# Mixture-of-experts slots: rows gathered by an index made on chip, shared tiles four ahead and five behind

**Profile.** One profiled execution on the slowest core, in us unless ns is written; L12 is line 12 of the kernel. 1 busy time (PEld: TensorE's weight loads), 2 busy tenths in 40 slices (PEclk: granted clock), 3 DMA queues, 4 the chain that ended last, 5 costly groups with the idle time before them and its releaser, 6 DMA issues.

```text
span 312.5 us, 5530 instructions
## 1 busy us (share of the span) xinstructions
PE 275.5 (88%) x1785; PEld 252.4 (81%) x1786; DVE 163.1 (52%) x385; ACT 129.3 (41%) x241; POOL 81.1 (26%) x98
## 2 busy tenths in 40 slices
PE   2869899999988977899799999889999999999940
PEld 2768789898877866799699876689999999999820
DVE  0047785666767446953646298344333333443236
ACT  2124465579363106345524491034444444444300
POOL 9603000370002000004702788203222222322210
PEclk9979999999999779999979999999999999999995
DMA  6986219959614545920000312512222222220057
GB/s 184 203 202 221 53 37 340 395 220 318 144 37 64 194 72 98 287 72 0 2 0 15 109 68 86 76 45 73 80 71 66 62 67 62 67 74 14 0 168 276
DMA packets 46263, 36.09 MB, mean 115 GB/s; under 512 B 24707, under 2 KB 41828, under 8 KB 46229
## 3 DMA queue, kind: packets, MB, share of 16 engines
q1 hardware_dynamic: 41900, 24.45, 28.5%
q0 software_dynamic: 3280, 8.78, 8.7%
q10 hardware_dynamic: 1064, 2.62, 2.7%
HBM read 25.02 MB, written 12.42 MB: 120 GB/s over the span
## 4 chain that ended last, share of the span: by engine, by line
PE 59%; DMA 10%; DVE 9%; SPq 7%; POOL 7%; issue 5%; ACT 2%; POOLq 0%; DVEq 0%; ACTq 0%
PE ps L1573 15%; PE ps L1591 9%; PE ps L1485 8%; POOL slot_dram L597 7%; PE ps L1321 7%; SPq L438 4%; PE ps L1330 4%; PE ps L1581 3%; DMA wnat<-in_L_attn_p_w_dram 3%; DMA mix_dram<-ogr 2%; PE ps L1423 2%; PE ps L1286 2%; DVE hb L1207 2%; PE ps L1537 2%; DMA xs<-mix_dram 1%
## 5 line engine op out<-in xcount | busy, mean ns | idle before, releaser
L605 POOL DMA_INDIRECT y_dram<-sl_y,idx x25 | 24.6, 985 | 76.3 <-ACT sl_y L797 76.3
L1573 PE MATMUL ps<-w12h,sl_xTh 128*128 x100 | 34.3, 343 | 0.4 <-DVE sl_xTl L1148 0.4
L1181 DVE TENSOR_TENSOR sl_hTl<-ps,sl_hTh 128x384 fp32r<-128x384 f32 x25 | 14.0, 558 | 37.8 <-ACT sl_hTh L791 37.8
L1573 PE MATMUL ps<-w12l,sl_xTh 128*128 x100 | 32.2, 322 | 0.0
L1573 PE MATMUL ps<-w12h,sl_xTl 128*128 x100 | 32.1, 321 | 0.0
L797 ACT ACTIVATE sl_y<-ps,gate 128x256 f32<-128x256 f32 x25 | 11.8, 474 | 42.1 <-PE ps L1591 42.1
L597 POOL DMA_INDIRECT slot_dram<-xn,posu x18 | 22.4, 1245 | 20.6 <-DVE posu L1136 15.5
L1485 PE MATMUL ps<-x2Th,ws12h 128*128 128x384 f32 (+1 forms) x72 | 25.0, 347 | 2.5 <-DVE hsT L1052 2.3
L1556 PE MATMUL ps<-ws,hsT 128*128 128x256 f32 (+3 forms) x108 | 26.9, 394 | 0.0
L1556 PEld LDWEIGHTS ps<-ws,hsT 128*128 128x128 f32 (+3 forms) x108 | 18.8, 187 | 7.3 <-issue 5.3
L1485 PE MATMUL ps<-x2Th,ws12l 128*128 128x384 f32 (+1 forms) x72 | 24.4, 338 | 0.0
(11 more groups left out here) (235 smaller groups left out, 696.8 us busy)
## 6 DMA issues: line engine op xcount, KB each, us to landing
w<-in_L_ffn_W_dram SPq DMA_DIRECT2D x16, 352.0 KB, 8.2
slot_dram<-empty POOLq DMA_DIRECT2D x1, 3250.0 KB, 13.0
sl_x<-slot_dram SPq DMA_DIRECT2D x25, 128.0 KB, 2.1
w<-in_L_ffn_W_dram SPq DMA_DIRECT2D x8, 256.0 KB, 4.1
ws<-in_L_ffn_Ws_dram SPq DMA_DIRECT2D x2, 704.0 KB, 5.1
hb<-h_dram SPq DMA_DIRECT2D x1, 1024.0 KB
mix_dram<-og SPq DMA_DIRECT2D x8, 128.0 KB
xs<-mix_dram SPq DMA_DIRECT2D x8, 128.0 KB, 2.0
```

The costliest lines, as they stand in the source:

```text
L605: pool.indirect_dma_start(out=y_dram, out_offset=bass.IndirectOffsetOnAxis(ap=idx[:, s:s + 1], axis=0), in_=sl_y[:, s % 2, :], in_offset=N ...
L1181: dve.tensor_tensor(sl_hTl[:, j, :], ps[:, 4 * j + 2, 0:KH * P], sl_hTh[:, j, :], ALU.subtract).then_inc(sl_hl, 1)
L1573: ins = pe.matmul(ps[:, 4 * j + n, 0:H], x[:, j, k * P:(k + 1) * P], w[:, at12], start=(k == 0 and w is w12hf and x is sl_xTh), stop=(k == ...
```

**Timings so far.**

| | before |
|---|---|
| time, median of 3 | 314.15 us (313.36 to 315.56) |
| profiled execution: time, span | 314.29 us, 312.5 us |
| TensorE busy (PE) | 275.5 us, 88% |
| VectorE busy (DVE) | 163.1 us, 52% |
| ScalarE busy (ACT) | 129.3 us, 41% |
| GpSimd busy (POOL) | 81.1 us, 26% |
| DMA moved | 36.09 MB |

**Task.**

```python
h = tok(x)                                  # 8x64 image patches -> 256 channels, plus positions
h = concat([h, txt], axis=1)                # 8 x 141 tokens, T = 1128 rows
h = h + attn(layernorm(h))                  # 16 heads of 16; linear attention with gates, then a projection
xf = layernorm(h)
router = xf @ Wg; top_logits, idx = top_k(router, 2)        # 8 experts, two for each token
w = zeros(T, 8).at[rows, idx].add(softmax(top_logits))
y = einsum('eth,ehc,te->tc', silu(xf @ W1) * (xf @ W2), W3, w)   # hidden 352 for each expert
out = h + y + (silu(xf @ Ws1) * (xf @ Ws2)) @ Ws3                # shared expert, hidden 704
```

**Modification.**

- The scatter to `slot_dram`, its zeroing (3250 KB), the slot loads and the loads of the tails are gone. The normalised rows are written twice, in order, to `xn_dram`; each slot is gathered from it by an indirect DMA on GpSimd's queue, which also keeps the scatter of each slot's result.
- The index and the gates of the slots are made on chip. VectorE compares positions with slot borders and builds 18 one-hot tiles `pick`; 18 matmuls (`select`, 128 x 50) sum (row number, gate) into the slots.
- Shared down tiles: four ahead of the slots, five behind. For the last two tiles TensorE adds the two rows of y in PSUM.
- Low parts of the expert weights: before the first slot up only 4 + 4 of VectorE's 13 are waited for; the rest follow, the last two in the first slot bodies. Three high parts move on ScalarE from among the shared ups to the end of attention. In `gpsimd`, the three low parts done there wait for all normalised tiles.
- In attention, `sums`, `spread` and `mixed` of a pair come sooner among the `layer2` and `project` pieces, and VectorE's pieces follow that order.

```diff
-    slot_dram = nc.dram_tensor("slot_dram", [SLOTS * P, ROW], F32, kind="Internal").ap()
+    xn_dram = nc.dram_tensor("xn_dram", [2 * T, C], F32, kind="Internal").ap()
...
-        xn2 = place("xn2", [P, TF, ROW], where=over)
+        at_xn2 = [over[0], over[0] + TF * C * 4]
+        xn2 = place("xn2", [P, TF, C], where=over)
+        pick = nc.alloc_sbuf_tensor_at("pick", [P, 2 * TF, P], F32, offset=at_xn2[0])
+        sl_xTh = place("sl_xTh", [P, 2, C], F32R, where=at_xn2)
+        sl_xTl = place("sl_xTl", [P, 2, C], F32R, where=at_xn2)
+        sl_y = place("sl_y", [P, 2, C], where=at_xn2)
+        sl_s = place("sl_s", [P, 2, H], where=at_xn2)
...
+        SUMS = 2 * P
...
-        DOWN = (6, 7, 4, 5)
-        BEFORE_SLOTS = 7
+        DOWN = (6, 7, 2, 3, 4, 5, 6, 0, 1)
+        ON_PE = (TF - 2, TF - 1)
+        BEFORE_SLOTS = 4
+        FIRST3 = 4
...
-            q.dma_start(yb[0:n, i, :], y_dram[2 * P * i:2 * (P * i + n), :].rearrange("(p k) c -> p (k c)", k=2)).then_inc(ld_y[i], 16)
+            rows = y_dram.rearrange("(k t) c -> t k c", k=2)[P * i:P * i + n]
+            q.dma_start(yb[0:n, i, :].rearrange("p (k c) -> p k c", k=2), rows).then_inc(ld_y[i], 16)
...
-            sp_.wait_ge(slot_out, 2 * TF * 16)
-            for s in range(2):
-                sp_.dma_start(sl_x[:, s, :], slot_dram[s * P:(s + 1) * P, 0:C]).then_inc(sl_ld[s], 16)
-            sp_.dma_start(tail[:, :, :], slot_dram[:, C:ROW].rearrange("(s p) c -> p s c", p=P)).then_inc(ld_tail, 16)
-            def slot_load(s, j):
-                sp_.wait_ge(sl_tx, s - 1)
-                sp_.dma_start(sl_x[:, j, :], slot_dram[bass.ds(s * P, P), 0:C]).then_inc(sl_ld[j], 16)
-            with sp_.Fori(1, SLOTS // 2) as i:
-                slot_load(2 * i, 0)
-                slot_load(2 * i + 1, 1)
-            slot_load(SLOTS - 1, 0)
...
+            for i0, i1 in ((0, EARLY), (EARLY, TF - 1)):
+                sp_.wait_ge(n2, i1)
+                for j in range(2):
+                    rows = xn_dram[j * T + i0 * P:j * T + i1 * P, :].rearrange("(i p) c -> p i c", p=P)
+                    sp_.dma_start(rows, xn2[:, i0:i1, :]).then_inc(xn_out, 16)
+            sp_.wait_ge(n2, TF)
+            for j in range(2):
+                sp_.dma_start(xn_dram[j * T + T - LAST:j * T + T, :], xn2[0:LAST, TF - 1, :]).then_inc(xn_out, 16)
...
-            pool.memset(empty[:, C:C + 1], NOBODY).then_inc(k_empty, 1)
-            pool.wait_ge(k_empty, 1)
-            pool.wait_ge(ld_we, 16 * 2 * E)
-            pool.dma_start(slot_dram.rearrange("(s p) c -> p s c", p=P),
-                           empty[:, :].unsqueeze(1).broadcast_to([P, SLOTS, ROW])).then_inc(slot_zero, 16)
...
+            pool.wait_ge(n2, TF)
             for e in POOL12:
                 low(w12, w12l, w12h, e, e)
 
-            pool.wait_ge(slot_zero, 16)
-            pool.wait_ge(rt_pos, 1)
-            for i in range(TF):
-                n = rows_of(i)
-                for j in range(2):
-                    pool.indirect_dma_start(
-                        out=slot_dram, out_offset=bass.IndirectOffsetOnAxis(ap=posu[0:n, j, i:i + 1], axis=0),
-                        in_=xn2[0:n, i, :], in_offset=None).then_inc(slot_out, 16)
-            pool.wait_ge(sl_g, 2)
+            def gather(s):
+                if s >= 2:
+                    pool.wait_ge(sl_tx, s - 1)
+                pool.indirect_dma_start(
+                    out=sl_x[:, s % 2, :], out_offset=None, in_=xn_dram,
+                    in_offset=bass.IndirectOffsetOnAxis(ap=idx[:, s:s + 1], axis=0),
+                    bounds_check=2 * T - 1, oob_is_err=False).then_inc(sl_ld[s % 2], 16)
+            pool.wait_ge(xn_out, 16 * 6)
+            pool.wait_ge(rt_idx, 1)
+            for s in range(4):
+                gather(s)
             for s in range(SLOTS):
+                if s + 4 < SLOTS:
+                    gather(s + 4)
                 pool.wait_ge(sl_yr, s + 1)
...
+            act.wait_ge(ld_we, 16 * 2 * E)
+            act.wait_ge(at_g, 3 * TI)
+            high12(0)
             act.wait_ge(at_o, 2 * TI)
             act.wait_ge(mix_out[B - 2], 32)
             act.wait_ge(mix_out[B - 1], 32)
             shared_high(1)
             mix_copy(TI - 1)
-            for i in range(4):
-                x2_copy(i)
+            x2_copy(0)
+            x2_copy(1)
+            high12(1)
+            x2_copy(2)
+            x2_copy(3)
             mix_copy(TI)
+            high12(2)
...
-                for v in nxt[0:2]:
+                for v in nxt[0:1]:
                     soft_in(v)
                 inverses(gp)
+                for v in nxt[1:2]:
+                    soft_in(v)
+                scaled(2 * gp)
+                scaled(2 * gp + 1)
+                for v in nxt[0:1]:
+                    soft_out(v)
                 for v in nxt[2:]:
                     soft_in(v)
-                for v in nxt[0:1]:
+                for v in nxt[1:2]:
                     soft_out(v)
-                scaled(2 * gp)
-                scaled(2 * gp + 1)
-                for v in nxt[1:]:
+                gate_mix(gp)
+                for v in nxt[2:]:
                     soft_out(v)
                 if nxt and gp >= 1:
                     stream(gp - 1)
-                gate_mix(gp)
...
-            dve.tensor_copy(posu[:, :, :], posf[:, :, :]).then_inc(rt_pos, 1)
             shared_h(KS + 7)
 
+            dve.wait_ge(k_late, LATE)
+            at_pos = posf[:, :, :].rearrange("p j t -> p (j t)")
+            def each(a, n):
+                return a.unsqueeze(2).broadcast_to([P, 2 * TF, n])
+            then(dve.tensor_tensor(reach[:, :, :], each(at_pos, SLOTS + 1),
+                                   slot_at[:, :].unsqueeze(1).broadcast_to([P, 2 * TF, SLOTS + 1]), ALU.is_ge))
+            then(dve.tensor_reduce(slot1[:, :], reach[:, :, :], AX_X, ALU.add))
+            then(dve.scalar_tensor_tensor(out=row_of[:, :], in0=slot1[:, :], scalar=-float(P), in1=at_pos, op0=ALU.mult, op1=ALU.add))
+            shared_h(KS + 8)
+            then(dve.tensor_tensor(inside[:, :, :], reach[:, :, 0:SLOTS], reach[:, :, 1:SLOTS + 1], ALU.subtract))
+            dve.tensor_tensor(what[:, :, 0, :], inside[:, :, :], each(row_y[:, :, :].rearrange("p j t -> p (j t)"), SLOTS),
+                              ALU.mult).then_inc(rt_pick, 1)
+            dve.tensor_tensor(what[:, :, 1, :], inside[:, :, :], each(odds[:, :, :].rearrange("p j t -> p (j t)"), SLOTS),
+                              ALU.mult).then_inc(rt_pick, 1)
+            def pick_rows(k):
+                dve.tensor_scalar(pick[:, k, :], row_no[:, :], row_of[:, k:k + 1], None, ALU.is_equal).then_inc(rt_pick, 1)
+            dve.wait_ge(xn_out, 16 * 6)
+            for k in range(4):
+                pick_rows(k)
+            shared_h(KS + 9)
+            for k in range(4, 10):
+                pick_rows(k)
+            shared_h(KS + 10)
+            for k in range(10, 16):
+                pick_rows(k)
+            assert KS + 12 == len(UPS)
+            shared_h(KS + 11)
+            for k in range(16, 2 * TF):
+                pick_rows(k)
             then(dve.tensor_tensor(cmps[:, :, :], upto[:, :].unsqueeze(1).broadcast_to([P, SLOTS, E]),
                                    slot_no[:, :].unsqueeze(2).broadcast_to([P, SLOTS, E]), ALU.is_le))
             then(dve.tensor_reduce(esl[:, :], cmps[:, :, :], AX_X, ALU.add))
             then(dve.tensor_scalar(esl[:, :], esl[:, :], float(E - 1), None, ALU.min))
             dve.tensor_copy(esu[:, :], esl[:, :]).then_inc(rt_done, 1)
-            for v in range(KS + 8, len(UPS)):
-                shared_h(v)
+            low12(3)
+            dve.wait_ge(rt_sum, 2 * TF)
+            then(dve.tensor_scalar(fetched[:, :], ps[:, 4, SUMS:SUMS + SLOTS], NOBODY, None, ALU.add))
+            dve.tensor_copy(idx[:, :], fetched[:, :]).then_inc(rt_idx, 1)
+            dve.tensor_copy(gate[:, :], ps[:, 4, SUMS + SLOTS:SUMS + 2 * SLOTS]).then_inc(rt_gate, 1)
             def x_low(s, j):
                 dve.wait_ge(sl_xh, s + 1)
                 dve.tensor_tensor(sl_xTl[:, j, :].rearrange("p (k c) -> p k c", k=KC), ps[:, 4 * j:4 * j + 2, 384:512],
                                   sl_xTh[:, j, :].rearrange("p (k c) -> p k c", k=KC), ALU.subtract).then_inc(sl_xl, 1)
 
-            def gates():
-                dve.wait_ge(ld_tail, 16)
-                dve.tensor_tensor(dg[:, :], tail[:, :, 1], tail[:, :, 2], ALU.subtract).then_inc(sl_d, 1)
-                dve.tensor_tensor(own[:, :], tail[:, :, 3], esl[:, :], ALU.is_equal).then_inc(sl_d, 1)
-                dve.tensor_scalar(twice[:, :], tail[:, :, 0], 2.0, 1.0, ALU.mult, ALU.add).then_inc(sl_d, 1)
-                dve.wait_ge(sl_d, 3)
-                dve.tensor_tensor(idx[:, :], twice[:, :], own[:, :], ALU.subtract).then_inc(sl_g, 1)
-                dve.tensor_tensor(dg[:, :], dg[:, :], own[:, :], ALU.mult).then_inc(sl_d, 1)
-                dve.wait_ge(sl_d, 4)
```

(177 more changed lines are left out.)

28 lines of the change are left out of this document (8 added, 20 removed).

**Predicted.** Where the change acts most, a chain of transfers (18 scatters, their landing, the tail load) was taken to bound the kernel, not TensorE. Terms -8 + 0.5 + 0.5 - 1.5 + 0.5 = -8 gave 306.2 us, range 302.5 to 311.0.

**Effect.** The edit saved 3.5% of the run time.

| | before | after |
|---|---|---|
| time, median of 4 | 313.75 us (311.8 to 315.56) | 302.25 us (300.49 to 303.32) |
| ratio, 95% interval | | 0.9651 (0.9595 to 0.9706) |
| profiled execution: time, span | 314.29, 312.5 us | 302.33, 300.6 us |

What follows compares the result with a forecast made beforehand.

Steps and rivals of the forecast that it cites:

- the largest term: Positions to first slot product: with the transfer chain gone, the first product comes at about 197 us, 8 us sooner.
- The four smaller terms: Low parts in first slot bodies +0.5 us, tail +0.5, attention -1.5, high parts delaying the shared ups +0.5.
- VectorE's low parts set the start: Before the first slot product: after the index at 182 us, low parts take 11.5 us, shared additions and slot pieces about 3.
- The rival: Slot loop: gather and scatter on GpSimd's queue stretch 25 slots by 0.4 us each; kernel 316 us; no separate chance given.
- the last two low parts, charged 0.5 us: First slot bodies: the last two low parts fit into VectorE's slack, costing about 0.5 us.
- The tail was charged 0.5 us: After the last slot's matmuls: 4.5 tiles take 11.8 us, about what was there already; with pair sums, 0.5 us charged.
- Attention was given 1.5 us: Attention: earlier products shorten the wait for xs, taking 1.5 us off.
- The moved high parts were charged 0.5 us: End of attention: three high parts on ScalarE delay the shared ups by about 0.5 us.

**Why the prediction was right, and where its steps were off.**

The forecast was 306.2 us (302.5 to 311.0), from 314.15 before; measured were 302.25 from 313.75. The ratio of 0.9651 on 314.15 gives 303.2, near the lower end of the range. The direction held, and so did the size of the largest term. The sum was -8 us, and the stages of the traces add up to -14.0, of which 2.1 went to the front, which has the same code and took 74.1 us in the changed kernel's trace after 72.0. The four smaller terms were off:

| stage | forecast, us | traces, us |
|---|---|---|
| positions to first slot product | -8 | -8.5 |
| attention | -1.5 | -3.3 |
| shared ups and router | +0.5 | -3.5 |
| slots | +0.5 | -0.3 |
| tail | +0.5 | +1.6 |

**The main cause, and its share.** The largest gain is that the scatter chain is gone and the tiles that hid it are moved: the stretch between positions and first slot product went from 36.8 to 28.3 us. Neither half does it alone. With the gather, the index made on chip and seven tiles ahead as before, the stretch took 36.1 us (0.7 saved); with four tiles ahead and the scatters kept, 37.8 us, and the kernel was 1.1% slower than before. In the kernel before, two chains ran side by side. The scatters and loads ended with the tails' landing at 203.7 us, and TensorE's down tiles ended at 197.3, with filler behind them:

```profile
176.51 20.84 PE L1556 MATMUL ps<-ws,hsT 128*128 128x256 f32 x84
197.28 3.39 PE L1226 MATMUL ps<-ident 128*128 128x128 f32 x28
```

The new kernel also puts 4.0 us of `select` matmuls ahead of the tiles, so with all seven tiles kept TensorE takes as long as the scatters did. Net of the tail's 1.6 us the slot part is 7.2 us of the 14.0, and attention and router together bring 6.8. With the slot part alone in the kernel (attention's order and ScalarE's copies as before), the median was 309.84 us beside 313.32 before: 3.5 us, less than a third of the whole gain, in part as a lower clock cost 1.7 us of the stretch there. So the scatter chain is the largest cause, and not most of the gain.

**"VectorE's low parts set the start" was the wrong step there.** The forecast had VectorE busy for 14.5 us between index and first product, with TensorE's tiles done under it. VectorE did take 15.1 us, from 176.95 to 192.01, but 2.1 of them it waited for TensorE's tiles. TensorE's selects, four tiles and turns run without a gap to 188.7 us, and VectorE adds its last few us behind them. Three tiles more ahead, 3 x 2.97 = 8.9 us of TensorE, moved the start by 7.9; had low parts set it, the first of them would have been free. So only about 1 us of the stretch is VectorE's. The two engines end so close together that the size came out right by luck.

**The rival did not happen.** The forecast's way to a slower kernel was that GpSimd's queue, with a gather and a scatter in each slot, stretches each slot by 0.4 us. A gather occupies GpSimd for 1.02 us and a scatter for 1.03 (medians), in slots of 3.54 us; the 25 slots take 90.3 us after 90.6. Nor did the last two low parts, charged 0.5 us, show in the first slots: their first two products are 3.35 us apart, 3.37 before.

**The tail was charged 0.5 us and cost 1.6.** The forecast took 1.30 us for half a shared down tile and made 11.8 us of the 4.5 tiles behind the slots (nine times 1.30 is 11.7). That row is of the first half; the other half has the last block, of 64 rows, and the 0.33 us gaps of issue around it. A whole tile takes 2.97 us and the 4.5 took 13.38. With the 1.94 us in which TensorE adds the rows of y for the last two tiles, it ends last.

**Attention was given 1.5 us and brought 3.3.** The wait for the reloaded rows (`xs`) was seen in one place. Over the stage TensorE waited for them 4.8 us in the kernel before, 1.8 in the changed one, and 5.3 in the changed one with the old order alone put back, where the stage took 59.6 us instead of 55.7. The clock shows no part in it: 0.94 over the stage in all three.

**The moved high parts were charged 0.5 us, and their stage brought 3.5.** The forecast looked at ScalarE's three copies, which at the end of attention cost next to nothing (the stage takes 55.7 us with them and 55.5 without), and not at what hangs on them: GpSimd's three low parts of 3.2 us each. In the kernel before they ran until 154.39 us, and VectorE's first comparison of the router, 72 elements, stood from 152.35 to 154.48. In the changed kernel they start at 132.56, under operations that read one of their inputs from PSUM and are no longer for it (0.56 us for a shared product with GpSimd at work and without), and end at 142.15. With only their start put off until the logits are ready, and ScalarE's order untouched, they made three operations of 72 elements 2.66, 3.07 and 2.80 us long and cost 9.6 us of the stage.

The Trainium skill (SBUF — State Buffer, Who interferes with whom) says that a VectorE instruction with two SBUF inputs contends with a GpSimd instruction that reads SBUF, and that one with at most one SBUF input, outside the two-port modes, does not; by that rule the comparisons wait and the reductions pass. The trace agrees: the reductions between the stalled operations took 0.23 us.

With the stall alone between two kernels the stage differs by 2.0 us; the other 1.5 of the 3.5 came with a granted clock of 0.83 from 158 to 166 us in the kernel before, after TensorE had waited for the router (busy for 5.68 of the 8 us from 150 to 158). That the clock fell because of the stall was not tried by itself, and with the stall and a clock of 1.00 the slot part alone shows that it need not fall.

Not settled: why the clock fell behind the selects in three of the kernels and not in the others (1.7 us; those with attention's old order, the old place of the high parts, or both), and why the front of the traced execution of the kernel before was 2 us faster than that of the others.

**What to carry to other kernels.**

Where a long transfer chain is hidden under filling work, the two are one knot: measure how far apart they end before taking one away, and move the filler in the same step. Then take the largest part of a change alone as well: here it brought less time by itself than its stage suggests. When copies are moved between engines' idle places, follow who is released by them; here a GpSimd product that ScalarE releases held up a VectorE operation of 0.23 us for 2 us, and TensorE waited for it. Judge the granted clock over a whole stage: in a window of 8 us it differed by 0.2 between two kernels that have the same clock over the stage. Price a block by the distance between two of its kind in the trace, not by a part of it.

**What the runs showed of the hardware.**

- A VectorE `tensor_tensor` of 72 elements with both inputs in SBUF takes 0.23 us, and up to 3.07 us while GpSimd runs a `tensor_tensor` on SBUF; with three of them back to back (9.40 us) three such operations were stalled, one by each, and the reductions between them took 0.23 us.
- The other way round: GpSimd's issue of an indirect DMA of 128 rows took 0.96 to 0.99 us in the kernel before (the first 1.25) until VectorE began its low parts, which have two SBUF inputs, and 1.23 to 2.01 us in seven of nine while they ran. Timeline of GpSimd:

```profile
179.01 0.96 POOL L597 DMA_INDIRECT slot_dram<-xn,posu  x1 [0.30 <-issue]
180.28 2.01 POOL L597 DMA_INDIRECT slot_dram<-xn,posu  x1 [0.30 <-issue]
```

  VectorE's first low part starts at 179.84. In the changed kernel the first two gathers, beside low parts, took 1.36 and 2.35 us, and the median of all is 1.02. That the one causes the other was not tried apart.
- After 8.65 us without work TensorE's granted clock was 0.50 from 200 to 210 us, the lower of its two levels (1.2 and 2.4 GHz), and it took 3.90 us over twelve matmuls that take 1.92 at full clock.
- An indirect gather of 128 rows of 1 KB landed 2.1 to 3.2 us after its issue (median 2.7), beside the scatters on the same queue.
